# One adder convolution, 32 channels a group: merged corners put on four quads, a seventh VectorE buffer, input without border rows

## The chip, the cores and the metric

One Trainium2 chip, one core (core 0) of it. The metric is the device time of one execution in microseconds; the times given are those of 3 runs, and of one further execution under the profiler.

## The reference, cut to what matters

Two layers work on an image batch of shape (32, 128, 28, 28) in float32. The first is a residual block of two "shift + adder" convolutions, and takes nearly all of the time:

```python
def adder_conv(x, w):                      # out = -sum |patch - weight|, 3x3, pad 1
    patches = conv_general_dilated_patches(x, (3, 3), (1, 1), padding=[(1, 1), (1, 1)])
    return lax.map(lambda wc: -jnp.sum(jnp.abs(p - wc[None, :, None]), axis=1), wf)

out = adder_conv(shift_conv(x, w_shift1), w_add1)      # shift_conv: an ordinary 3x3 convolution,
out = relu(batchnorm(out, bn1_gamma, bn1_beta))        # weights rounded to powers of two
out = adder_conv(shift_conv(out, w_shift2), w_add2)
x = relu(batchnorm(out, bn2_gamma, bn2_beta) + residual)
```

The second layer turns each image into 784 tokens and runs a causal linear attention and a top-2 mixture of 8 experts over them.

## The kernel before, in words

`build` (L1410) calls `adder_layer` (L130) twice, a batch-norm scale after each, and then `token_layer`. An adder layer works on 8 chunks of 4 images. Of a chunk, `y` holds the shift convolution, 128 input channels on the partitions and 3136 pixels (112 rows of 28, the rows of the four images interleaved).

An output channel needs, for each of nine taps (NW, N, NE, WEST, MID, EAST, SW, S, SE), the sum over input channels of |y - w| on a shifted window. One instruction of an engine makes such a tile in SBUF, at most 3136 pixels a partition (3024 for a tap on an edge, 2916 on a corner): ScalarE by Abs (L465), or VectorE as max(y, w) (L380), for |y - w| = 2 max(y, w) - y - w; what lacks is added by `planes`. TensorE sums over the partitions with a weight strip whose one column is -1 or -2 (L582). It takes four output channels at once, one in each group of 32 columns: a **quad** is four tiles, and its matmuls go bank by bank over 7 PSUM banks of 448 pixels.

A channel is one step of the output index: four output channels, nine taps each. It has only 8 quads, since in each group one corner tile is **merged**: VectorE makes the tile of a neighbouring tap (`MERGED`, L34), and then adds max(y, w) of the corner into the part of it that the corner covers (L389, SCALAR_TENSOR_TENSOR). A table `CHANNEL` (L39) says for each of the eight quads the tap of each group and who makes the tile: a is ScalarE, v VectorE, m VectorE with a merged corner. A chunk is 32 channels, 256 quads, 480 ScalarE and 544 VectorE tiles; the order of each engine's work follows from the table alone.

```python
MERGED = ((N, NW), (WEST, NW), (EAST, NE), (N, NE))
CHANNEL = (
    ((N, N, N, N), "maam"),
    ((MID, MID, MID, MID), "avva"),
```

Within a quad VectorE makes the merged bases first, then the plain tiles, then the corners, each corner behind a semaphore of its base (L374 to L390). Tiles lie in two rings, 5 buffers of ScalarE and 6 of VectorE (`ACT_SLOTS`, `DVE_SLOTS`, L27). A buffer comes free when TensorE has finished the quad that read it: `freed_by` (L124) gives the quad, and L379 and L464 wait for it. TensorE waits for all four tiles of a quad (L577, L578).

Two more things share the engines. While a chunk is summed, the shift convolution of the next one goes through TensorE in 7 pieces of nine taps, one tap matmul (L559) ahead of every second or third quad of some channels, and ScalarE keeps its results (L441, L446). At the end of a chunk the sums are copied out of PSUM, banks 0, 2, 4, 6 by ScalarE (L476) and 1, 3, 5 by VectorE (L396), and `open_sums` (L588) writes the `planes` term into each bank anew (L595) before the next chunk's first quad. `results_out` puts these copies behind the first tiles of the next chunk: ahead of tile `ACT_AHEAD` = 3 and `DVE_AHEAD` = 4. In the last chunk of a layer there is no next convolution.

Of the kernel before, what the change touches and what calls it, by code (L numbers as in the profile page):

```python
# [5 lines left out]
F32 = mybir.dt.float32  # L6
# [123 lines left out]
def adder_layer(nc, name, chunks, load_chunk, norm, w_shift, w_add, store, stats_out):  # L130
# [4 lines left out]
    with ctx:  # L135
        def sb(n, shape, dt=F32):
            return ctx.enter_context(nc.sbuf_tensor(f"{name}_{n}", shape, dt))
# [29 lines left out]
        out_rows = xin[:, IMGS:IMGS + ROWS, :]  # L167
        out_now = out_rows.rearrange("p r w -> p (r w)")
# [114 lines left out]
        @block.sync  # L283
        def _(sp):
            def spread_sums(c):
                sp.wait_ge(sum_kept, BANKS * (c + 1))
                for tap in range(TAPS):
                    (r0, r1), (c0, c1) = rows_within(tap), cols_within(tap)
                    sp.dma_start(plane(TAPS + tap)[:, r0:r1, c0:c1], window(plane(SUM_ROW), tap)).then_inc(planes_in, 16)

            sp.dma_start(wraw, w_shift).then_inc(weights_in, 16)
            sp.dma_start(wadd_flat, w_add).then_inc(weights_in, 16)
            sp.sem_inc(stored, 16 * store.dmas)
            load_chunk(sp, out_rows, 0, input_in)
# [10 lines left out]
            load_chunk(sp, out_rows, 1, input_in)  # L305

            def chunk_io(c, parity, more):
                if more or parity == 0:
                    spread_sums(c + 1)
                sp.wait_ge(act_kept, (c + 2) * N_ACT_BANKS)  # L310
                sp.sem_inc(passed, 1)
                sp.wait_ge(dve_kept, (c + 2) * N_DVE_BANKS)
                store(sp, out_now, c, stored)
                if more:
                    sp.wait_ge(stored, 16 * store.dmas * (c + 2))
                    sp.sem_inc(passed, 1)
                    sp.wait_ge(counted, BANKS * (c + 2))
                    load_chunk(sp, out_rows, c + 2, input_in)

            over_chunks(sp, lambda c, parity, more: chunk_io(c, parity, not isinstance(c, int)))  # L320
            sp.wait_ge(stored, 16 * store.dmas * (chunks + 1))

        @block.gpsimd
        def _(pool):
            pool.memset(xin[:, 0:IMGS, :], 0.0).then_inc(cleared, 1)
            pool.memset(xin[:, IMGS + ROWS:, :], 0.0).then_inc(cleared, 1)
            pool.memset(ones[:], 1.0).then_inc(cleared, 1)
            pool.memset(strip[:], 0.0).then_inc(cleared, 1)
            pool.memset(tap_strip[:], 0.0).then_inc(cleared, 1)
            pool.memset(ones_row, 1.0).then_inc(cleared, 1)  # L330
# [3 lines left out]
            pool.wait_ge(cleared, 9)  # L334
# [173 lines left out]
        def _(pe):  # L508
# [25 lines left out]
            def piece(ps, row0):  # L534
                for tap in (MID,) + tuple(t for t in range(TAPS) if t != MID):
                    last = pe.matmul(piece_out(ps, tap), wq[:, tap, :], piece_in(tap, row0), start=(tap == MID), stop=(tap == SE),  # L536
                                     skip_group_check=True)
# [931 lines left out]
```

## Time and profile before

| what | value |
|---|---|
| median of 3 runs | 26051.5 us (26048.82 to 26055.19) |
| profiled execution, own time | 26056.41 us |
| its span, first to last instruction | 26054.6 us |
| TensorE matmul (PE) busy | 24134.2 us, 93% |
| VectorE (DVE) busy | 22511.7 us, 86% |
| ScalarE (ACT) busy | 21534.7 us, 83% |
| mean granted TensorE clock | 0.956 |

Busy time of TensorE counts matmuls that overlap in the array once, and its ends are modelled; so what bounds the kernel is read from the waits, and from the steps between the starts of quads. The granted clock is 1 at 2.4 GHz and 0.5 at 1.2 GHz.

### The profile page before, as it was taken

Reading aid. Unit: us, or ns where it says so; the run is one execution under the profiler, and the core shown is the slowest. Engines: PE = TensorE matmul, PEld = TensorE weight load, DVE = VectorE, ACT = ScalarE, POOL = GpSimd, SP = SyncE. Lnnn points to the kernel's source line nnn. Section 1 sums busy time; section 2 is a strip of 40 time slices with the busy share of each in tenths; the row PEclk is TensorE's granted clock in tenths of the full one; section 3 lists DMA queues with packets and bytes.
Section 4 is the critical chain, followed back from the end, with each engine's and each line's share of the span. In section 5 each row is a group of like instructions: output and inputs, shape, how many; then the busy total and the mean of one; then the engine's idle time right before and its main releaser. Section 6 shows DMA issues by size and latency. Waiting matters only on the chain. (4 is left out here: it accounts for less than half of the span.)

```text
span 26054.6 us, 523492 instructions
## 1 busy us (share of the span) xinstructions
PE 24134.2 (93%) x239444; PEld 8958.5 (34%) x239444; DVE 22511.7 (86%) x14754; ACT 21534.7 (83%) x9419; POOL 142.3 (1%) x181
## 2 busy tenths in 40 slices
PE   9999999999999999998999999999999999999898
PEld 3333333333333333333333333333333333333466
DVE  7888888888888888897888888888888888889766
ACT  7888888888888888887888888888888888888633
POOL 0000000000000000000000000000000000000000
PEclk9999999999999999999999999999999999999899
DMA  0000000000000000000000000000000000000000
GB/s 8 1 6 1 7 1 1 6 1 6 1 6 1 1 6 1 4 1 11 1 1 6 1 6 1 4 4 1 7 1 6 1 3 5 1 4 1 14 26 24
DMA packets 264857, 127.31 MB, mean 5 GB/s; under 512 B 246504, under 2 KB 247792, under 8 KB 260720
## 3 DMA queue, kind: packets, MB, share of 16 engines
q1 hardware_dynamic: 262768, 95.01, 2.4%
q8 instruction: 1854, 30.38, 0.5%
q14 instruction: 235, 1.93, 0.0%
HBM read 54.56 MB, written 38.54 MB: 4 GB/s over the span
## 5 line engine op out<-in xcount | busy, mean ns | idle before, releaser
L465 ACT ACTIVATE l_act_ring<-l_y,l_wadd 128x3024 f32<-128x3024 f32 (+2 forms) x7680 | 20829.4, 2787 | 3322.8 <-PE l_psum L582 3319.6
L582 PE MATMUL l_psum<-l_dve_ring,l_strip 128*32 128x448 f32 (+2 forms) x121856 | 21650.1, 538 | 1523.8 <-DVE l_dve_ring L389 1523.8
L582 PE MATMUL l_psum<-l_act_ring,l_strip 128*32 128x448 f32 (+2 forms) x107520 | 21693.4, 539 | 0.0
L380 DVE TENSOR_SCALAR l_dve_ring<-l_y,l_wadd 128x3024 f32<-128x3024 f32 (+2 forms) x8704 | 15030.7, 1779 | 2936.5 <-PE l_psum L582 2818.3
L582 PEld LDWEIGHTS l_psum<-l_dve_ring,l_strip 128*32 128x32 f32 x121856 | 7114.4, 112 | 8927.3 <-issue 6831.6
L582 PEld LDWEIGHTS l_psum<-l_act_ring,l_strip 128*32 128x32 f32 x107520 | 7062.8, 113 | 6623.1 <-issue 6481.3
L389 DVE SCALAR_TENSOR_TENSOR l_dve_ring<-l_y,l_wadd,l_dve_ring 128x2916 f32<-128x2916 f32 x2048 | 6614.8, 3251 | 0.0
L559 PE MATMUL l_psum<-l_xin,l_wq 128*128 128x432 f32 (+1 forms) x1764 | 883.3, 582 | 0.0
L1161 ACT ACTIVATE t_scaled<-t_psum,t_gate 112x128 f32<-112x128 f32 x896 | 256.3, 370 | 393.7 <-PE t_psum L1288 393.7
L1059 DVE SCALAR_TENSOR_TENSOR t_t<-t_psum,t_gate,t_t 112x128 f32<-112x128 f32 x896 | 313.5, 350 | 297.5 <-PE t_psum L1288 273.6
L1288 PE MATMUL t_psum<-t_w_expert,t_norm_b_ch 128*112 128x512 f32 x896 | 437.4, 611 | 93.4 <-ACT t_scaled L1161 61.2
L559 PEld LDWEIGHTS l_psum<-l_xin,l_wq 128*128 128x128 f32 x1764 | 262.2, 188 | 553.9 <-issue 553.9
L595 PE MATMUL l_psum<-l_planes,l_planes_w 18*128 18x448 f32 x224 | 166.2, 914 | 131.4 <-DVE l_xin L396 109.6
L1299 PE MATMUL t_psum<-t_ident,t_scaled 112*128 112x112 f32 x1792 | 262.3, 290 | 0.0
L1299 PEld LDWEIGHTS t_psum<-t_ident,t_scaled 112*128 112x128 f32 x1792 | 222.0, 195 | 24.8 <-issue 1.6
L1288 PEld LDWEIGHTS t_psum<-t_w_expert,t_norm_b_ch 128*112 128x112 f32 x896 | 142.1, 178 | 224.2 <-issue 149.3
L1120 ACT COPY t_t_tok<-t_psum 112x896 f32<-112x896 f32 x32 | 29.0, 906 | 177.2 <-PE t_psum L1217 177.2
L1233 PE MATMUL t_psum<-t_norm_a_ch,t_w_qkv 128*128 128x448 f32 (+1 forms) x256 | 147.4, 745 | 1.0 <-ACT t_norm_a_ch L1125 1.0
L595 PEld LDWEIGHTS l_psum<-l_planes,l_planes_w 18*128 18x128 f32 x224 | 66.2, 308 | 219.6 <-DVE l_xin L396 119.7
L650 POOL MEMSET bn_half<- 128x1 f32 x2 | 0.2, 100 | 24486.4 <-POOLq L135 24486.4
L498 ACT ACTIVATE l_y<-l_psum 128x448 f32<-128x448 f32 x14 | 7.6, 544 | 147.4 <-PE l_psum L536 147.4
L1125 ACT COPY t_out_ch<-t_psum 128x448 f32<-128x448 f32 x64 | 28.0, 488 | 117.0 <-PE t_psum L1301 117.0
(145 smaller groups left out, 3089.4 us busy)
## 6 DMA issues: line engine op xcount, KB each, us to landing
l_xin<-x SPq DMA_DIRECT2D x32, 392.0 KB, 7.5
kept<-l_xin SPq DMA_DIRECT2D x8, 1568.0 KB, 5.1
l_xin<-kept SPq DMA_DIRECT2D x8, 1568.0 KB, 6.5
kept<-l_xin SPq DMA_DIRECT2D x32, 392.0 KB, 17.1
t_conv_in<-kept SPq DMA_DIRECT2D x32, 392.0 KB, 3.1
t_x_in<-x SPq DMA_DIRECT2D x32, 392.0 KB, 3.7
out<-t_out_ch SPq DMA_DIRECT2D x32, 392.0 KB, 2.4
l_act_ring<-w_shift SPq DMA_DIRECT2D x2, 576.0 KB, 3.9
```

The costliest lines, as they stand in the source:

```text
L380: made = dve.tensor_scalar(tile, window(y[parity], tap), w_of(g, j, tap), None, ALU.max)
L389: dve.scalar_tensor_tensor(part, window(y[parity], corner), w_of(g, j, corner), part, ALU.max, ALU.add).then_inc(dve_tiles, 1)
L465: act.activation(tile_of(act_ring, ACT_SLOT[t], tap), window(y[parity], tap), ACT.Abs, bias=w_of(g, j, tap), scale=-1.0).then_inc(act_tile ...
L559: last = pe.matmul(piece_out(piece_ps, tap[n]), wq[:, tap[n], :], piece_in(tap[n], k * BANK_ROWS), start=(n == 0), stop=(n == TAPS - 1), s ...
L582: done = pe.matmul(bank_out(g, tap, b), pick(j, 0 if maker == "a" else 1), bank_in(tile, tap, b), start=False, stop=False, skip_group_chec ...
L595: pe.matmul(dist[:, b, :], planes_w[:, :], planes[0:2 * TAPS, b * BANK_PIX:(b + 1) * BANK_PIX], start=True, stop=False, skip_group_check=True)
L1059: dve.scalar_tensor_tensor(t3[:, t, :], psum[0:TT, EXPERTS + 1, (e - ACT_E) * C:(e - ACT_E + 1) * C], gate[:, t, e:e + 1], src[:, t, :], A ...
L1120: act.copy(t_tok[:, :, :], by_tokens(T01)).then_inc(t_tok_ready, 1)
L1161: last = act.activation(scaled[:, t, e, :], psum[0:TT, EXPERTS, e * C:(e + 1) * C], ACT.Identity, bias=0.0, scale=gate[:, t, e:e + 1])
L1233: last = pe.matmul(ps, w_qkv[:, s, :], norm_a_ch[:, at], start=True, stop=True)
L1288: pe.matmul(psum[0:TT, EXPERTS + half, :], norm_b_ch[:, cols(t)], w_expert[:, half * PER_BANK * C:(half + 1) * PER_BANK * C], start=True, ...
L1299: pe.matmul(ch_tile(B67, t), scaled[:, t, e, :], ident[0:TT, 0:TT], start=False, stop=False)
```

## The change

The table is written anew: the merged corners sit on the quads N (group 0), WEST (1), EAST (2) and MID (3), one in each, where two sat on N before; the base of group 3 is MID instead of N. The corners' quads move to second, fourth and sixth place. The counts for a channel stay: 15 ScalarE tiles, 17 VectorE tiles, 4 corners. VectorE's ring has 7 buffers, and ScalarE's copies at the end of a chunk stand ahead of its tile 2 instead of 3. The space comes from `xin`, which loses its two border rows (4 image rows each, with their two memsets); so the tap matmuls of the shift convolution leave out the rows beyond the image, in the first and the last bank, and from one statistics buffer that both layers use. Lines of the changed kernel are smaller by 4 in `adder_layer` (L380 becomes L376, L389 L385, L396 L392).

```diff
-ACT_SLOTS, DVE_SLOTS = 5, 6
-ACT_AHEAD, DVE_AHEAD = 3, 4
+ACT_SLOTS, DVE_SLOTS = 5, 7
+ACT_AHEAD, DVE_AHEAD = 2, 4
-MERGED = ((N, NW), (WEST, NW), (EAST, NE), (N, NE))
+MERGED = ((N, NW), (WEST, NW), (EAST, NE), (MID, NE))
...
-    ((N, N, N, N), "maam"),
+    ((N, N, N, N), "mvaa"),
...
-        xin = sb("xin", [C, HP * IMGS, W])
+        xin = sb("xin", [C, ROWS, W])
...
-        def piece_in(tap, row0):
-            c0, c1 = cols_within(tap)
-            left = tap % 3 - 1
-            return xin[:, row0 + tap // 3 * IMGS:row0 + tap // 3 * IMGS + BANK_ROWS, c0 + left:c1 + left]
+        def piece_in(tap, b):
+            (r0, r1), (c0, c1) = bank_rows(tap, b), cols_within(tap)
+            up, left = (tap // 3 - 1) * IMGS, tap % 3 - 1
+            return xin[:, r0 + up:r1 + up, c0 + left:c1 + left]
...
-            pool.memset(xin[:, 0:IMGS, :], 0.0).then_inc(cleared, 1)
-            pool.memset(xin[:, IMGS + ROWS:, :], 0.0).then_inc(cleared, 1)
...
-        nc.sbuf_tensor("stats1", [C, chunks * BANKS, 6], F32) as stats1,
-        nc.sbuf_tensor("stats2", [C, chunks * BANKS, 6], F32) as stats2,
+        nc.sbuf_tensor("stats", [C, chunks * BANKS, 6], F32) as stats,
```

VectorE's own order in the first channel of a chunk, before. 3024 elements are edge taps, 3136 MID, 2916 corners; a row with x2 or x3 is that many tiles of one size, over the end of a quad too.

```order
L380 TENSOR_SCALAR l_dve_ring<-l_y,l_wadd 128x3024 x2
L389 SCALAR_TENSOR_TENSOR l_dve_ring<-l_y,l_wadd,l_dve_ring 128x108x27 x2
L380 TENSOR_SCALAR l_dve_ring<-l_y,l_wadd 128x3136 x2
L380 TENSOR_SCALAR l_dve_ring<-l_y,l_wadd 128x3024 x2
L389 SCALAR_TENSOR_TENSOR l_dve_ring<-l_y,l_wadd,l_dve_ring 128x2916
L380 TENSOR_SCALAR l_dve_ring<-l_y,l_wadd 128x2916 x2
L380 TENSOR_SCALAR l_dve_ring<-l_y,l_wadd 128x3024 x2
L389 SCALAR_TENSOR_TENSOR l_dve_ring<-l_y,l_wadd,l_dve_ring 128x2916
L380 TENSOR_SCALAR l_dve_ring<-l_y,l_wadd 128x2916 x2
L380 TENSOR_SCALAR l_dve_ring<-l_y,l_wadd 128x3024 x3
L380 TENSOR_SCALAR l_dve_ring<-l_y,l_wadd 128x2916 x2
```

The same place in the changed kernel:

```order
L376 TENSOR_SCALAR l_dve_ring<-l_y,l_wadd 128x3024 x2
L385 SCALAR_TENSOR_TENSOR l_dve_ring<-l_y,l_wadd,l_dve_ring 128x108x27
L376 TENSOR_SCALAR l_dve_ring<-l_y,l_wadd 128x2916 x3
L376 TENSOR_SCALAR l_dve_ring<-l_y,l_wadd 128x3024
L385 SCALAR_TENSOR_TENSOR l_dve_ring<-l_y,l_wadd,l_dve_ring 128x2916
L376 TENSOR_SCALAR l_dve_ring<-l_y,l_wadd 128x2916 x3
L376 TENSOR_SCALAR l_dve_ring<-l_y,l_wadd 128x3024 x2
L385 SCALAR_TENSOR_TENSOR l_dve_ring<-l_y,l_wadd,l_dve_ring 128x2916
L376 TENSOR_SCALAR l_dve_ring<-l_y,l_wadd 128x2916 x2
L376 TENSOR_SCALAR l_dve_ring<-l_y,l_wadd 128x3136 x2
L385 SCALAR_TENSOR_TENSOR l_dve_ring<-l_y,l_wadd,l_dve_ring 128x108x27
L376 TENSOR_SCALAR l_dve_ring<-l_y,l_wadd 128x3024 x2
```

The two corners that followed each other in the first quad are now one in the first and one in the seventh; seven tiles have 3024 elements instead of nine, and eight 2916 instead of six. In the third quad the corner follows its own base at once.

VectorE at the turn from one chunk to the next, from the new chunk's first tile to its first copy out of PSUM (REGISTER_ALU and ISA rows set up waits and addresses), before:

```order
L380 TENSOR_SCALAR l_dve_ring<-l_y,l_wadd 128x3024 x2
L388 ISA
L389 SCALAR_TENSOR_TENSOR l_dve_ring<-l_y,l_wadd,l_dve_ring 128x108x27
L388 REGISTER_ALU
L389 SCALAR_TENSOR_TENSOR l_dve_ring<-l_y,l_wadd,l_dve_ring 128x108x27
L380 TENSOR_SCALAR l_dve_ring<-l_y,l_wadd 128x3136
L379 REGISTER_ALU
L380 TENSOR_SCALAR l_dve_ring<-l_y,l_wadd 128x3136
L393 REGISTER_ALU
L395 ISA
L396 COPY l_xin<-l_psum 128x448
```

and in the changed kernel:

```order
L376 TENSOR_SCALAR l_dve_ring<-l_y,l_wadd 128x3024 x2
L384 ISA
L385 SCALAR_TENSOR_TENSOR l_dve_ring<-l_y,l_wadd,l_dve_ring 128x108x27
L375 REGISTER_ALU
L376 TENSOR_SCALAR l_dve_ring<-l_y,l_wadd 128x2916 x2
L389 REGISTER_ALU
L391 ISA
L392 COPY l_xin<-l_psum 128x448
```

One corner fewer stands ahead of the copies, and the two plain tiles are shorter.

## Rows read from the trace of the kernel before

**Rows 1.** Spans and granted TensorE clock, whole execution

```profile
core 0: 26054.6 us, clock 0.956
```

**Rows 2.** Windows: stretch us, PE, PEld, DVE, ACT, POOL busy, PEclk, DMA share, GB/s

```profile
109.20:10766.80 10657.60, 9947.59 (x101431) 3470.61 (x101430) 9387.47 (x4767) 9171.23 (x3486) 0.00 (x0) 0.96 0.02 3
6195.06:7717.40 1522.34, 1421.05 (x14491) 489.73 (x14490) 1341.51 (x682) 1310.18 (x498) 0.00 (x0) 0.96 0.02 4
10766.80:12236.66 1469.86, 1361.15 (x14337) 497.41 (x14336) 1322.35 (x673) 1284.52 (x478) 0.00 (x0) 0.95 0.01 1
...
12355.24:23013.83 10658.59, 9948.57 (x101432) 3470.62 (x101431) 9387.67 (x4767) 9190.69 (x3493) 0.00 (x0) 0.96 0.03 3
23013.83:24487.10 1473.27, 1364.56 (x14337) 498.06 (x14336) 1322.63 (x673) 1284.53 (x478) 0.00 (x0) 0.94 0.02 2
```

**Rows 3.** Waits, whole execution: who waited for whom, us in total, times, longest

```profile
ACT l_act_ring L465 <- PE l_psum L582: 3319.6, 1393, 19.5
DVE l_dve_ring L380 <- PE l_psum L582: 2818.3, 1574, 12.5
PE l_psum L582 <- DVE l_dve_ring L389: 1523.8, 496, 5.4
```

**Rows 4.** Windows, quad by quad, of a channel without taps: N, MID, corner, SE

```profile
11272.99:11279.70 6.71, 6.71 (x56) 2.32 (x60) 6.71 (x5) 2.24 (x1) 0.00 (x0) 0.75 0.00 1
11279.70:11284.96 5.26, 5.26 (x60) 1.89 (x56) 5.26 (x4) 5.00 (x2) 0.00 (x0) 1.00 0.01 3
...
11290.04:11294.93 4.89, 4.89 (x60) 1.89 (x56) 4.89 (x3) 4.89 (x3) 0.00 (x0) 1.00 0.01 3
...
11309.98:11318.51 8.53, 5.09 (x61) 1.79 (x54) 8.28 (x4) 8.25 (x4) 0.00 (x0) 0.93 0.00 0
```

**Rows 5.** Timeline of DVE, then PE, end of that channel: start us, us

```profile
11279.69 3.25 DVE L389 SCALAR_TENSOR_TENSOR l_dve_ring<-l_y,l_wadd,l_dve_ring 128x2916 f32<-128x2916 f32 x1
11282.86 6.79 DVE L380 TENSOR_SCALAR l_dve_ring<-l_y,l_wadd 128x2916 f32<-128x2916 f32 x4
...
11310.23 1.80 DVE L380 TENSOR_SCALAR l_dve_ring<-l_y,l_wadd 128x3024 f32<-128x3024 f32 x1 [1.63 <-PE l_psum L582]
11311.94 6.42 DVE L389 SCALAR_TENSOR_TENSOR l_dve_ring<-l_y,l_wadd,l_dve_ring 128x2916 f32<-128x2916 f32 x2
...
11318.51 0.74 PE L582 MATMUL l_psum<-l_dve_ring,l_strip 128*32 128x336 f32 x1 [3.44 <-DVE l_dve_ring L389]
```

**Rows 6.** Groups by shape, whole execution: count, busy us, mean ns, idle before

```profile
L380 DVE TENSOR_SCALAR l_dve_ring<-l_y,l_wadd 128x3024 f32<-128x3024 f32 x4608 | 8121.8, 1792 | 1939.2 <-PE l_psum L582 1821.0 <-ACT l_y L498 98.2
...
L389 DVE SCALAR_TENSOR_TENSOR l_dve_ring<-l_y,l_wadd,l_dve_ring 128x2916 f32<-128x2916 f32 x2048 | 6614.8, 3251 | 0.0
L380 DVE TENSOR_SCALAR l_dve_ring<-l_y,l_wadd 128x2916 f32<-128x2916 f32 x3072 | 5241.0, 1735 | 997.3 <-PE l_psum L582 997.3
...
L380 DVE TENSOR_SCALAR l_dve_ring<-l_y,l_wadd 128x3136 f32<-128x3136 f32 x1024 | 1848.8, 1848 | 0.0
```

**Rows 7.** Timeline of ACT in that channel: 13 tiles without a gap

```profile
11279.95 34.89 ACT L465 ACTIVATE l_act_ring<-l_y,l_wadd 128x3024 f32<-128x3024 f32 x13 [4.72 <-PE l_psum L582]
```

**Rows 8.** Windows: a WEST quad without, and one with, a convolution tap behind it

```profile
6301.66:6306.74 5.08, 5.08 (x61) 1.68 (x57) 5.08 (x4) 5.08 (x3) 0.00 (x0) 1.00 0.01 3
6350.35:6356.46 6.11, 6.11 (x62) 2.01 (x55) 6.10 (x4) 5.86 (x3) 0.00 (x0) 1.00 0.00 0
```

**Rows 9.** Timeline of DVE, then PE, at the turn of a chunk

```profile
6171.86 3.50 DVE L380 TENSOR_SCALAR l_dve_ring<-l_y,l_wadd 128x3024 f32<-128x3024 f32 x2 [1.69 <-PE l_psum L582]
6175.27 6.42 DVE L389 SCALAR_TENSOR_TENSOR l_dve_ring<-l_y,l_wadd,l_dve_ring 128x2916 f32<-128x2916 f32 x2
...
6185.13 1.68 DVE L396 COPY l_xin<-l_psum 128x448 f32<-128x448 f32 x3
...
6185.81 9.32 PE L595 MATMUL l_psum<-l_planes,l_planes_w 18*128 18x448 f32 x12 [7.84 <-DVE l_xin L396]
```

**Rows 10.** Windows: a stretch of that turn

```profile
6180.21:6200.69 20.48, 14.88 (x48) 5.38 (x52) 13.18 (x9) 3.48 (x2) 0.00 (x0) 0.50 0.19 79
```

More of the change, by code:

```diff
@@ L26 @@
 PER_GROUP = C // GROUPS
-ACT_SLOTS, DVE_SLOTS = 5, 6
-ACT_AHEAD, DVE_AHEAD = 3, 4
+ACT_SLOTS, DVE_SLOTS = 5, 7
+ACT_AHEAD, DVE_AHEAD = 2, 4
 NW, N, NE, WEST, MID, EAST, SW, S, SE = range(TAPS)
-MERGED = ((N, NW), (WEST, NW), (EAST, NE), (N, NE))
+MERGED = ((N, NW), (WEST, NW), (EAST, NE), (MID, NE))
 CHANNEL = (
-    ((N, N, N, N), "maam"),
-    ((MID, MID, MID, MID), "avva"),
-    ((WEST, WEST, WEST, WEST), "amva"),
-    ((NE, NE, NW, NW), "vava"),
+    ((N, N, N, N), "mvaa"),
+    ((NE, NE, NW, NW), "vvav"),
+    ((WEST, WEST, WEST, WEST), "amaa"),
+    ((SW, SW, SW, SW), "avvv"),
     ((EAST, EAST, EAST, EAST), "vama"),
-    ((SW, SW, SW, SW), "avav"),
-    ((S, S, S, S), "vavv"),
-    ((SE, SE, SE, SE), "avav"),
+    ((SE, SE, SE, SE), "vaav"),
+    ((MID, MID, MID, MID), "avam"),
+    ((S, S, S, S), "avva"),
 )
@@ L166, in adder_layer @@
         side_rows = [dve_ring[0:1, 1 + i, :] for i in range(2)]
-        out_rows = xin[:, IMGS:IMGS + ROWS, :]
-        out_now = out_rows.rearrange("p r w -> p (r w)")
+        out_now = xin[:].rearrange("p r w -> p (r w)")
         psum = ctx.enter_context(nc.psum_tensor(f"{name}_psum", [C, 8, 512], F32))
@@ L203, in adder_layer @@
         W_STEPS = 10
-        N_CLEARED = 15
+        N_CLEARED = 13
         EDGE_DMAS = 13
@@ L236, in bank_in, with piece_out @@
             return tile[:, r0 - first:r1 - first, :]
-        def piece_in(tap, row0):
-            c0, c1 = cols_within(tap)
-            left = tap % 3 - 1
-            return xin[:, row0 + tap // 3 * IMGS:row0 + tap // 3 * IMGS + BANK_ROWS, c0 + left:c1 + left]
-        def piece_out(ps, tap):
-            c0, c1 = cols_within(tap)
-            return rows_of(ps)[:, :, c0:c1]
+        def piece_in(tap, b):
+            (r0, r1), (c0, c1) = bank_rows(tap, b), cols_within(tap)
+            up, left = (tap // 3 - 1) * IMGS, tap % 3 - 1
+            return xin[:, r0 + up:r1 + up, c0 + left:c1 + left]
+        def piece_out(ps, tap, b):
+            (r0, r1), (c0, c1) = bank_rows(tap, b), cols_within(tap)
+            return rows_of(ps)[:, r0 - b * BANK_ROWS:r1 - b * BANK_ROWS, c0:c1]
         def plane(row):
@@ L293, in _ @@
             sp.sem_inc(stored, 16 * store.dmas)
-            load_chunk(sp, out_rows, 0, input_in)
+            load_chunk(sp, xin[:, :, :], 0, input_in)
             sp.wait_ge(cleared, N_CLEARED)
@@ L304, in _ @@
             spread_sums(0)
-            load_chunk(sp, out_rows, 1, input_in)
+            load_chunk(sp, xin[:, :, :], 1, input_in)
             def chunk_io(c, parity, more):
@@ L317, in chunk_io @@
                     sp.wait_ge(counted, BANKS * (c + 2))
-                    load_chunk(sp, out_rows, c + 2, input_in)
+                    load_chunk(sp, xin[:, :, :], c + 2, input_in)
             over_chunks(sp, lambda c, parity, more: chunk_io(c, parity, not isinstance(c, int)))
@@ L333, in _ @@
                 pool.memset(row, 0.0).then_inc(cleared, 1)
-            pool.wait_ge(cleared, 9)
+            pool.wait_ge(cleared, 7)
             for row, col in zip(side_rows, (0, W - 1)):
@@ L532, in _, with piece @@
             last.then_inc(planes_w_made, 1)
[L534 to L537, printed above, removed]
+            CONV_TAPS = (MID,) + tuple(t for t in range(TAPS) if t != MID)
+            def piece(ps, b):
+                for tap in CONV_TAPS:
+                    last = pe.matmul(piece_out(ps, tap, b), wq[:, tap, :], piece_in(tap, b), start=(tap == MID),
+                                     stop=(tap == CONV_TAPS[-1]), skip_group_check=True)
                 last.then_inc(piece_done, 1)
@@ L547, in _ @@
             for b in range(BANKS):
-                piece(dist[:, b, :], b * BANK_ROWS)
+                piece(dist[:, b, :], b)
             for b in range(BANKS):
@@ L554, in next_piece @@
             def next_piece(c, k, n):
-                tap = (MID,) + tuple(t for t in range(TAPS) if t != MID)
+                tap = CONV_TAPS[n]
                 if n == 0:
@@ L558, in next_piece @@
                     pe.wait_ge(sum_kept, BANKS * (c + 1) + k)
-                last = pe.matmul(piece_out(piece_ps, tap[n]), wq[:, tap[n], :], piece_in(tap[n], k * BANK_ROWS), start=(n == 0),
+                last = pe.matmul(piece_out(piece_ps, tap, k), wq[:, tap, :], piece_in(tap, k), start=(n == 0),
                                  stop=(n == TAPS - 1), skip_group_check=True)
@@ L1425, in build @@
     ):
-        adder_layer(nc, "l1", chunks, ImageLoads(x), None, w_shift1, w_add1, ChunkStore(kept1), stats1)
-        batch_norm_scale(nc, "bn1", stats1, gamma1, beta1, bn1[:, 0:1], bn1[:, 1:2])
+        adder_layer(nc, "l1", chunks, ImageLoads(x), None, w_shift1, w_add1, ChunkStore(kept1), stats)
+        batch_norm_scale(nc, "bn1", stats, gamma1, beta1, bn1[:, 0:1], bn1[:, 1:2])
         adder_layer(nc, "l2", chunks, ChunkLoad(kept1), (bn1[:, 0:1], bn1[:, 1:2]), w_shift2, w_add2,
-                    ImageStores(kept2), stats2)
-        batch_norm_scale(nc, "bn2", stats2, gamma2, beta2, bn2[:, 0:1], bn2[:, 1:2])
+                    ImageStores(kept2), stats)
+        batch_norm_scale(nc, "bn2", stats, gamma2, beta2, bn2[:, 0:1], bn2[:, 1:2])
         token_layer(nc, images, image_of(kept2), image_of(x.rearrange("n c h w -> n c (h w)")), bn2[:, 0:1],
```

1 line of the change is left out of this document (removed).

## The prediction

> **What bounds the kernel now.** First the spans: 26,054.6 us with a mean granted clock of 0.956 [rows 1]. Then the windows by stage [rows 2]: the two adder layers fill all but 26,054.6 - 10,657.60 - 1,469.86 - 10,658.59 - 1,473.27 = 1,795.3 us, which the change leaves alone (starts of the layers, batch norm, token layer). A chunk with a next convolution takes (10,657.60 + 10,658.59) / 14 = 1,522.6 us, a last one 1,470 to 1,473. In such a chunk VectorE is busy for 1,341.5 us and ScalarE for 1,310.2: neither fills it, and neither does TensorE. So I read the waits [rows 3]: the two makers wait for TensorE (3,319.6 and 2,818.3 us, buffers not yet free), and TensorE waits for VectorE's corner, 1,523.8 us in 496 waits, about one to each of the 512 channels.
>
> Quad by quad [rows 4] the place is plain: MID takes 5.26 us, a corner 4.89, an edge quad 5.08 [rows 8], all at clock 1.00; but SE lasts 8.53, since the quad N behind it isn't ready, and N then takes 6.71 at a clock of 0.75, of which 6.71 x 0.25 = 1.68 us are lost to the clock at half (1.2 GHz). The cause is in the order of buffers [rows 5]. N has two merged bases. Going back six VectorE tiles from the second of them one comes to the first S tile, so its buffer is free only when S has been summed: it starts at 11,310.23, 0.25 us after SE does. Behind it come 1.71 us for this base and 6.42 for two corners, to 11,318.36, and TensorE starts at 11,318.51, after 3.44 us of idleness. A channel loses 3.44 + 1.68 = 5.12 us. At the turn of a chunk it is worse [rows 9]: VectorE makes both bases, both corners and two MID tiles before its copies, TensorE waits 7.84 us for the first of them, and the clock stays at 0.50 for 20.48 us [rows 10], over the opening of the sums and most of the first quad.
>
> **What the change does, part by part.**
>
> *TensorE's own need* is nearly unchanged. A channel is 6.71 x 0.75 = 5.03 for N, 5.26 for MID, three edges and three corners at 5.08 and 4.89: 40.20 us (with 5.12 lost 45.32, against 45.52 in the sum of that channel's windows, so the method holds to 0.2). 32 channels: 1,286.4. A convolution tap costs 6.11 - 5.08 = 1.03 [rows 8], 63 of them 64.9; now that no wait hides any of them I count all. The rows left out at the border shorten 6 of the 63 by a quarter of their columns, under 2 us a chunk: nothing. Opening the sums took 9.25 us for six banks at half clock [rows 9], from 6,185.81 to the first quad at 6,195.06: 1.54 a bank, so 10.8 for seven at half and 5.4 at full clock. I take 8, because the long wait ahead of it goes but the rows don't show what the opening alone does to the clock. Need of a chunk: 1,286.4 + 64.9 + 8 = 1,359.3.
>
> *VectorE's need.* Four tiles in a row took 6.79 us [rows 5], where their own times, 2 x 1.735 + 2 x 1.792 [rows 6], make 7.05: each overlaps the next by 0.09. So a tile costs 1.70 (edge), 1.65 (corner), 1.76 (MID), and a merged corner 3.17 (11,279.69 to 11,282.86). After: 7 x 1.70 + 8 x 1.65 + 2 x 1.76 + 4 x 3.17 = 41.3, against 41.4 before. On WEST the corner follows its own base at once; it loses the overlap and waits for a semaphore: at least 0.09, at most 0.34 (with the 0.25 of a TensorE release); I take 0.13, the nearer end, since it is one engine's own signal. A chunk stays at about 1,341.5 us, a last chunk at 32 x 41.4 = 1,326, and about 3 us for the first fill.
>
> *ScalarE's need.* 13 tiles without a gap take 34.89 us, 2.68 each [rows 7]. Two of fifteen grow from 2,916 to 3,024 elements, by 4%: 0.2 us a channel, 1,310.2 + 6.4 = 1,317 a chunk.
>
> *The wait.* With seven buffers and the new table I go back seven VectorE tiles from each tile of a quad. For N's second tile that is the first SE tile, free when MID begins, two quads (10 us) before N; WEST's is the first S tile, free at the start of N; EAST's are corner tiles, free at the start of WEST; MID's are SW tiles, free at the start of EAST. Every release comes nearly 10 us ahead of need, and the longest job behind one is MID's, 2 x 1.76 + 3.17 + 0.25 = 6.9. So no buffer holds TensorE up, and only the total counts: VectorE 1,341.5 under TensorE's 1,359.3. VectorE's own waits for TensorE shrink to what these differ by. ScalarE keeps five buffers; its tightest place is WEST with three tiles, where the third buffer is free only at the start of the corner quad, 4.89 us before WEST: 0.25 + 2.7 leave 1.9 us. N, EAST, MID and S have one such tile each, with about as much. What comes late next, if anything, is therefore a ScalarE tile of WEST, on the occasions when ScalarE has just served the convolution. What that leaves TensorE to wait, no row shows: at least 0, at most about 1 us a channel, a third of today's wait. I take 0.2, because the slack stays above 1.5: 6.4 us a chunk. With the wait the halved stretch behind it goes, 1.68 us a channel.
>
> *The turn.* VectorE now makes two bases, one corner and two corner-sized tiles ahead of the copies, 2 x 1.70 + 3.17 + 2 x 1.65 = 9.9 us instead of 13.3, and all four tiles have their buffers by the start of the last quad, 5.08 us before its end; so the 7.84 us go. Some half clock may remain in the first quad: between 0 and 2.8 us (the 5.6 us from 6,195.06 to 6,200.69 at half [rows 10]); I take 3 with rounding up. That ScalarE's copies move ahead by one tile only brings them earlier, and queues nothing on TensorE's path.
>
> *The rest.* Two memsets fewer on GpSimd and one statistics buffer lie in the layers' starts, where VectorE's work on the weights comes first: nothing; if that cover were gone, they are two instructions a layer.
>
> **The sum.** A chunk: 1,359.3 + 6.4 + 3 = 1,368.7. A last chunk: VectorE bounds it, 1,329. Span: 1,795.3 + 14 x 1,368.7 + 2 x 1,329 = 23,615. The profiled execution's own time is 1.8 above its span, and the median 4.9 below that time, so the forecast for the median is 23,612, rounded **23,615 us**, 9.4% less.
>
> Here a page speaks against one term. The granted clock is 0.956 over the whole span [rows 1], so half clock takes 0.044 x 26,054.6 = 1,146 us, and my sum returns 512 x 1.68 = 860 of it and some 75 at the turns. The Trainium skill, TensorE: Matmul & The Clock Gate, part 1 (the HAM clock gate), advises not to fit the ramp of the clock, as its penalty is below 1% of a typical span. By that at most 261 us would come back, and the estimate would be 24,290; the trace disagrees, 4.4% against 1%.
>
> **The rivals.**
> - *A short wait and its half clock stay.* The three engines' needs are within 3.2% (1,359, 1,342, 1,317), and whatever delays a maker by more than its slack comes back each channel. For it: 512 equal channels repeat any fault. Against: 1.5 us of slack everywhere. With 1 us and 1.68 in each channel: 23,615 + 448 x 2.48 + 64 x 1.7 = 24,835.
> - *The clock still falls once a channel*, though the waits are short, as the taps break the stream of quads. For: half clock also stands over the opening, where TensorE works. Against: quads with taps run at 1.00 [rows 8]. 23,615 + 860 = 24,475. The Trainium skill's figure above belongs to this case, with its 24,290.
> - *Slower.* TensorE's loss now sits at one quad; the change could cut it into several. It decides from (1,522.6 - 1,359.3) / 32 = 5.1 us a channel. Its place is ScalarE's late buffers on WEST, EAST and MID: three waits of 0.3 us, each with a halved stretch of 1.68, are 5.9 us a channel. Chunks of 1,549 and last ones of 1,519: 26,520. Against: one wait now brings one such stretch, a wait of 0.3 has none shown.
> - *The change doesn't do what it says*: the seventh buffer falls out of turn, as 544 tiles are not a multiple of seven, and N waits as before: 26,050. Against: only the last twelve of 544 tiles use six buffers.
>
> **Chances.** The forecast's case 0.81; a short wait 0.07; clock alone 0.08; slower 0.03; nothing 0.01. The range covers the first case by its bounds: below, no waits, an opening at full clock: 14 x 12 + 12 less, 23,435; above, 1 us of wait a channel without half clock (+358) and the opening at half (+39): 24,012; so 23,420 to 24,050. Faster by over 0.2% (52 us, about what a measurement of this kernel can tell) 0.96, within it 0.01, slower 0.03.
>
> **What would show it.** Right: TensorE's wait for VectorE's corner falls from 1,523.8 to under 150 us; N takes 5.1 us at clock 1.00; the mean clock rises to about 0.99 in the layers; PE steps of 8.5 are gone; VectorE is busy over 97% of a chunk; the wait for the copies at the turn falls under 2 us. Wrong: a wait on ScalarE's tiles at WEST, channels over 44 us, or a clock that stays near 0.96.

## The result, and the profile after

The changed kernel takes **23752.3 us** (median of 4 runs, 23748.96 to 23756.38), the kernel before 26053.35 in the same series: a ratio of 0.9117, 95% interval 0.9101 to 0.9133, 8.8% less. The forecast was 23,615, with a range of 23,420 to 24,050.

Span and clock (beside [rows 1]), the page's busy time of each engine, and from the view of waits the three that answer to [rows 3] and the one for ScalarE, of the whole execution:

```profile
core 0: 23753.1 us, clock 0.989
```

```profile
PE 23326.9 (98%) x239444; PEld 9000.7 (38%) x239444; DVE 22393.8 (94%) x14754; ACT 21611.5 (91%) x9419; POOL 141.8 (1%) x177
```

```profile
ACT l_act_ring L461 <- PE l_psum L580: 936.7, 1200, 12.4
DVE l_dve_ring L376 <- PE l_psum L580: 642.8, 613, 13.0
...
PE l_psum L580 <- DVE l_dve_ring L385: 74.1, 80, 1.3
...
PE l_psum L580 <- ACT l_act_ring L461: 44.4, 133, 2.3
```

TensorE's wait for VectorE's corner has gone from 1,523.8 us to 74.1, and both makers wait for TensorE much less: VectorE 642.8 instead of 2,818.3 us, ScalarE 936.7 instead of 3,319.6.

Windows of the changed kernel: the seven full chunks and the last one of each layer (beside [rows 2]), then pieces of the turn from the third to the fourth chunk and of the fourth chunk's tenth channel (N, SW, MID, S) and eleventh (NE, WEST, SW with a tap behind it), beside [rows 4, 8, 10]. Columns as in [rows 2].

```profile
107.28:9760.06 9652.78, 9615.68 (x101431) 3443.33 (x101431) 9338.38 (x4767) 9203.78 (x3486) 0.00 (x0) 1.00 0.02 4
9760.06:11087.61 1327.55, 1296.94 (x14337) 551.78 (x14336) 1313.62 (x674) 1290.56 (x478) 0.00 (x0) 1.00 0.01 1
...
11203.87:20861.34 9657.47, 9612.77 (x101432) 3437.21 (x101431) 9338.82 (x4766) 9223.56 (x3493) 0.00 (x0) 1.00 0.03 4
20861.34:22190.02 1328.68, 1298.07 (x14337) 552.16 (x14336) 1314.76 (x675) 1290.63 (x479) 0.00 (x0) 1.00 0.03 2
...
4231.19:4242.44 11.25, 10.14 (x19) 3.86 (x15) 11.21 (x9) 9.28 (x6) 0.00 (x0) 0.61 0.34 143
4242.44:4249.97 7.53, 7.53 (x59) 2.27 (x61) 0.29 (x1) 0.00 (x0) 0.00 (x0) 0.67 0.01 2
...
4629.07:4634.17 5.10, 5.10 (x57) 1.84 (x60) 5.07 (x3) 5.10 (x2) 0.00 (x0) 1.00 0.00 0
4644.14:4649.04 4.90, 4.90 (x61) 1.81 (x56) 4.90 (x3) 4.65 (x2) 0.00 (x0) 1.00 0.01 3
4659.02:4664.31 5.29, 5.29 (x63) 1.87 (x62) 5.29 (x4) 5.29 (x3) 0.00 (x0) 1.00 0.01 3
4664.31:4669.54 5.23, 5.23 (x62) 1.81 (x58) 5.23 (x4) 5.18 (x4) 0.00 (x0) 1.00 0.00 0
...
4674.64:4680.48 5.84, 5.59 (x61) 2.39 (x54) 5.84 (x4) 5.84 (x4) 0.00 (x0) 1.00 0.00 0
4680.48:4685.58 5.10, 5.10 (x57) 1.93 (x61) 5.10 (x4) 5.10 (x2) 0.00 (x0) 1.00 0.01 3
4685.58:4691.54 5.96, 5.96 (x63) 2.06 (x55) 5.96 (x4) 5.82 (x4) 0.00 (x0) 1.00 0.00 0
```

A full chunk takes (9,652.78 + 9,657.47) / 14 = 1,379.3 us instead of 1,522.6, a last one 1,328 instead of 1,472. N takes 5.10 us at clock 1.00 where it took 6.71 at 0.75, and S, now the quad ahead of it, 5.23: the step of 8.5 is gone. What is left at half clock is the turn: the opening of the sums, 11.25 us at 0.61, and the first quad, 7.53 at 0.67 (the two rows from 4231.19 on). The timeline of that turn, beside [rows 9], VectorE and then TensorE:

```profile
4226.30 3.25 DVE L385 SCALAR_TENSOR_TENSOR l_dve_ring<-l_y,l_wadd,l_dve_ring 128x2916 f32<-128x2916 f32 x1
4229.46 3.38 DVE L376 TENSOR_SCALAR l_dve_ring<-l_y,l_wadd 128x2916 f32<-128x2916 f32 x2
4232.76 1.68 DVE L392 COPY l_xin<-l_psum 128x448 f32<-128x448 f32 x3
...
4231.30 1.01 PE L593 MATMUL l_psum<-l_planes,l_planes_w 18*128 18x448 f32 x2
4233.43 9.08 PE L593 MATMUL l_psum<-l_planes,l_planes_w 18*128 18x448 f32 x12 [1.11 <-DVE l_xin L392]
```

TensorE waits 1.11 us for the first copy instead of 7.84; the opening itself still takes 9.08 us for six banks.

### The profile page after: what moved, and what is told of

Same layout as the page of the kernel before. It is cut to its first block and busy times, and to the rows that moved or that the text cites. A ratio compares the mean times of both kernels' runs of the same rounds, so it can differ in the third digit from the quotient of the medians.

```text
span 23753.1 us, 523506 instructions
## 1 busy us (share of the span) xinstructions
PE 23326.9 (98%) x239444; PEld 9000.7 (38%) x239444; DVE 22393.8 (94%) x14754; ACT 21611.5 (91%) x9419; POOL 141.8 (1%) x177
## 5 line engine op out<-in xcount | busy, mean ns | idle before, releaser
L461 ACT ACTIVATE l_act_ring<-l_y,l_wadd 128x3024 f32<-128x3024 f32 (+2 forms) x7680 | 20905.9, 2798 | 956.1 <-PE l_psum L580 936.7
L580 PE MATMUL l_psum<-l_dve_ring,l_strip 128*32 128x432 f32 (+3 forms) x121856 | 20940.9, 523 | 87.7 <-DVE l_dve_ring L385 74.1
L580 PE MATMUL l_psum<-l_act_ring,l_strip 128*32 128x432 f32 (+3 forms) x107520 | 20887.4, 526 | 39.8 <-ACT l_act_ring L461 39.8
L376 DVE TENSOR_SCALAR l_dve_ring<-l_y,l_wadd 128x2916 f32<-128x2916 f32 (+2 forms) x8704 | 14908.2, 1770 | 739.0 <-PE l_psum L580 642.8
L580 PEld LDWEIGHTS l_psum<-l_act_ring,l_strip 128*32 128x32 f32 x107520 | 6829.9, 110 | 6843.0 <-issue 6614.4
L580 PEld LDWEIGHTS l_psum<-l_dve_ring,l_strip 128*32 128x32 f32 x121856 | 6957.4, 110 | 6486.5 <-issue 5693.8
L385 DVE SCALAR_TENSOR_TENSOR l_dve_ring<-l_y,l_wadd,l_dve_ring 128x2916 f32<-128x2916 f32 x2048 | 6658.8, 3251 | 18.1
L1294 PEld LDWEIGHTS t_psum<-t_gate_t,t_bias_expert 56*128 56x128 f32 x448 | 67.4, 188 | 115.6 <-issue 104.5
```

The lines of the kernel that those rows point to most:

```text
L376: made = dve.tensor_scalar(tile, window(y[parity], tap), w_of(g, j, tap), None, ALU.max)
L385: dve.scalar_tensor_tensor(part, window(y[parity], corner), w_of(g, j, corner), part, ALU.max, ALU.add).then_inc(dve_tiles, 1)
L461: act.activation(tile_of(act_ring, ACT_SLOT[t], tap), window(y[parity], tap), ACT.Abs, bias=w_of(g, j, tap), scale=-1.0).then_inc(act_tile ...
L580: done = pe.matmul(bank_out(g, tap, b), pick(j, 0 if maker == "a" else 1), bank_in(tile, tap, b), start=False, stop=False, skip_group_chec ...
L1294: pe.matmul(ch_tile(B67, t), bias_expert[:, t * C:(t + 1) * C], gate_t[:, :], start=True, stop=False)
```

## Experiments

The theory of the prediction: N's second base got its buffer one quad late, a long wait in each channel and the halved stretch behind it followed, and nothing takes their place. Its rivals: short waits stay and bring the half clock, the clock falls once a channel by itself, or the change only cuts one wait into several. One question more is whether the table, the buffer or only both together remove the wait.

**The table alone**, with six buffers:

```diff
-ACT_SLOTS, DVE_SLOTS = 5, 7
+ACT_SLOTS, DVE_SLOTS = 5, 6
```

> The changed kernel with six VectorE buffers instead of seven: the new table alone. Theory A (each of the two remedies alone takes the long wait away): going back six tiles from N's second tile one comes to SE, free when MID begins, two quads ahead of N, as with seven; so TensorE's wait for VectorE's corners stays under 300 us in all, the mean clock near 0.99, and the time is 23,700 to 23,950 us. Theory B (the seventh buffer carries the gain, the new table only moves the corners): the waits return at a thousand us or more, with half clock behind them, and the time is 25,500 to 26,000.

Measured: 23849.9 us, ratio 0.9154 (0.9138 to 0.9169), clock 0.988. The wait for the corner is 113.2 us. The table alone brings nearly everything. Counting the buffers back shows why: six tiles back from N's second tile is the second SE tile, seven back the first, so the same quad frees both; the same holds for WEST (both tiles of the quad S), EAST (two of the quad NE) and MID (two of SW). With the table the seventh buffer is still worth some 0.4% (0.9154 against 0.9117): in its trace TensorE waits 39 us less for corners (74.1 instead of 113.2), 25 less for the copies at the turns (15.6 instead of 40.5) and 10 less for ScalarE.

**The buffer alone**, with the old table and `ACT_AHEAD` = 3:

```diff
-MERGED = ((N, NW), (WEST, NW), (EAST, NE), (MID, NE))
+MERGED = ((N, NW), (WEST, NW), (EAST, NE), (N, NE))
...
-    ((N, N, N, N), "mvaa"),
+    ((N, N, N, N), "maam"),
```

> The changed kernel with the table, the merged pairs and ScalarE's ahead count of before: the seventh buffer alone (and the input without border rows). Theory A (each remedy alone takes the long wait away): going back seven from N's second base one comes to an SW tile, free when S begins, 9.97 us ahead of N, and the job behind it is 0.25 + 1.71 + 6.42 = 8.4 us; 1.6 us of slack. The time is 23,700 to 24,000; at the turns VectorE still makes both corners of N ahead of its copies, 3 to 4 us more at each of 14 turns than in the changed kernel. Theory B' (the new table carries the gain): the 3.4 us wait before N stays in most channels, 25,500 or more.

Measured: 23821.1 us, ratio 0.9141 (0.9125 to 0.9156), clock 0.986. Its waits of TensorE:

```profile
PE l_psum L580 <- DVE l_dve_ring L385: 97.6, 90, 2.2
PE l_psum L593 <- DVE l_xin L392: 85.8, 14, 6.1
```

So either part removes the wait in the channels, and the two do not add up: with either, N's second tile has its buffer a quad (5 us) earlier. The table also takes one of the two corners off N; which of its two effects does it, this pair of runs does not show, and the run with five buffers below does. What this kernel lacks against the whole change is the turn: with two corners ahead of the copies TensorE waits 6.1 us there, 85.8 in 14 turns, against 15.6 after the whole change.

**The input without border rows alone**, in the kernel before (its `piece_in` changed as there, the two memsets gone):

```diff
-        xin = sb("xin", [C, HP * IMGS, W])
+        xin = sb("xin", [C, ROWS, W])
```

> Neither the table nor the seventh buffer: only the input without border rows, the shorter tap matmuls and the shared statistics buffer. All theories: the time of before, 26,020 to 26,060 us, since 6 of 63 taps lose a quarter of their columns (under 2 us in each of 14 chunks), partly hidden under the wait. A gain of over 100 us would mean that these parts carry some of what I put down to the table and the buffer.

Measured: 26015.3 us, ratio 0.9983 (0.9973 to 0.9992), TensorE's wait for the corner 1526.2 us as before. That is 5 us under the expected range. The gain of 46 us is 3.3 a chunk, above what the shorter taps were priced at (under 2); what the rest is was not followed up.

**Five buffers with the new table**: does a short wait cost a halved stretch?

```diff
-ACT_SLOTS, DVE_SLOTS = 5, 7
+ACT_SLOTS, DVE_SLOTS = 5, 5
```

> The changed kernel with five VectorE buffers: the new table with buffers that come free late. Going back five, EAST's second tile is free one quad (4.89 us) ahead of EAST, and 0.25 + 3.41 + 3.17 = 6.8 us of work stand behind it; MID's likewise, 0.25 + 3.52 + 3.17 = 6.9; WEST and N one tile and one corner, 5.2 us. So waits of about 1.9, 2.0, 0.4 and 0.1 us less what the overlap gives, some 3.5 us a channel in short pieces where before it was 3.44 in one. Theory A (the clock falls only behind a long wait): the granted clock stays over 0.98 and the time is about 23,750 + 512 x 3.5 = 25,550. Rival C (short waits cost half clock too, the rival that could have ended slower than before): the clock falls below 0.95 and the time goes past 26,050, up to 27,300 with two halved stretches of 1.68 us a channel.

Measured: 25712.6 us, ratio 0.9867 (0.9851 to 0.9884), clock 0.981. Its wait for the corner, and its windows WEST to MID of one channel (behind the fourth, SE, stands one of the sums over the next chunk's input, L564):

```profile
PE l_psum L580 <- DVE l_dve_ring L385: 1530.9, 1449, 3.1
```

```profile
5002.28:5007.38 5.10, 5.10 (x57) 1.84 (x60) 4.89 (x3) 3.43 (x3) 0.00 (x0) 1.00 0.00 0
5007.38:5014.35 6.97, 5.08 (x60) 1.69 (x53) 6.72 (x4) 6.72 (x3) 0.00 (x0) 1.00 0.01 2
5014.35:5019.45 5.10, 5.10 (x57) 1.86 (x60) 3.24 (x2) 4.13 (x2) 0.00 (x0) 1.00 0.00 0
5019.45:5026.54 7.09, 5.81 (x63) 1.93 (x55) 6.84 (x4) 6.84 (x3) 0.00 (x0) 1.00 0.00 0
5026.54:5031.83 5.29, 5.29 (x57) 1.85 (x61) 5.06 (x3) 4.20 (x2) 0.00 (x0) 1.00 0.01 3
```

```profile
PE 23814.8 (93%) x239444; PEld 8964.5 (35%) x239444; DVE 22508.4 (88%) x14754; ACT 21666.6 (84%) x9419; POOL 141.6 (1%) x177
```

(The last row is the page's busy time of each engine.) TensorE waits as long in total as before, 1,531 against 1,524 us, but in 1,449 pieces of 1.06 us on average instead of 496 of 3.07, and in the channel shown the quads behind them run at clock 1.00 (5.10 and 5.29). In the changed kernel TensorE is busy for 23,326.9 us, in the one before for 24,134.2, 807 more, and here for 488 more. So a short wait costs at most 488 / 1,449 = 0.34 us of longer matmuls, where the rivals (a short wait with its half clock; the slower case) priced 1.68. The clock explains less than half of it: it takes 0.019 x 25,711.9 = 489 us here and 0.011 x 23,753.1 = 261 in the changed kernel, 228 more, and what makes up the other 260 was not followed up. Short waits are not free, and some do bring a half clock, but the rivals' price falls. Theory A has the clock right (over 0.98) and is 160 us too low.

The same run tells what the table does for N. Behind MID of the channel shown come S and N, windows and then VectorE:

```profile
5031.82:5037.09 5.27, 5.26 (x60) 1.69 (x52) 5.01 (x3) 4.96 (x3) 0.00 (x0) 1.00 0.00 0
5037.09:5042.19 5.10, 5.10 (x56) 1.86 (x60) 4.89 (x3) 5.10 (x3) 0.00 (x0) 1.00 0.01 3
```

```profile
5032.08 1.79 DVE L376 TENSOR_SCALAR l_dve_ring<-l_y,l_wadd 128x3024 f32<-128x3024 f32 x1 [0.48 <-PE l_psum L580]
5033.79 3.25 DVE L385 SCALAR_TENSOR_TENSOR l_dve_ring<-l_y,l_wadd,l_dve_ring 128x2916 f32<-128x2916 f32 x1
```

N's second tile starts 0.26 us after S does, one quad ahead of N, as late as in the kernel before (0.25 us after SE). But one corner stands behind it instead of two, and the quad ahead of N takes 5.27 us instead of 8.53. So one corner less on N is enough by itself; the earlier buffer is the other remedy.

The remaining runs look for the 138 us by which the forecast was too low. Each changes one thing in the changed kernel.

**Statistics ahead.** In one chunk TensorE was seen to wait 4.0 us for a VectorE tile where the second channel begins, behind VectorE's seven statistics:

```diff
-                tiles(c + 1, 1 - parity, 0, HEAD, lambda: results(c))
-                statistics(c)
+                tiles(c + 1, 1 - parity, 0, HEAD, lambda: (results(c), statistics(c)))
```

> The changed kernel with one edit: VectorE's seven statistics of a finished chunk stand right behind its copies out of PSUM, where it now idles 7.49 us for TensorE, instead of behind the whole first channel. Theory A (the 4.0 us that TensorE waits for VectorE's tile once a chunk, where the second channel begins, come from the statistics in front of that tile): the wait goes, 14 x 4.0 = 56 us, so about 23,696 us, ratio to before about 0.9096; the wait of TensorE for VectorE's plain tiles at that place below 1 us. Theory B (VectorE has lost that time already at the turn, and anything moved ahead only makes its next tiles late): the wait turns up in the first channel instead, and the time stays within 20 us of 23,752.

Measured: 23731.9 us, ratio 0.9109 (0.9096 to 0.9121): 20 us less, not 56. Theory A was built on one chunk. A wait of that size exists only at the third and fifth chunk of the first layer, and one of 2.3 us at those of the second. There, in the timelines of the changed kernel, VectorE's corner for N, the last of its work for that quad, and then TensorE's first matmul of N:

```profile
2900.98 3.25 DVE L385 SCALAR_TENSOR_TENSOR l_dve_ring<-l_y,l_wadd,l_dve_ring 128x2916 f32<-128x2916 f32 x1
...
2907.97 0.48 PE L580 MATMUL l_psum<-l_dve_ring,l_strip 128*32 128x336 f32 x2 [3.96 <-DVE l_dve_ring L376]
```

VectorE had ended its last part of N at 2,904.2 and ScalarE its last tile of N at 2,903.4, so 3.7 us before TensorE began all four tiles were ready, and the tile named can't have held it. It is the place where the program's loop over pairs of chunks jumps back on TensorE; the step from S to N is 9.22 us there, and 5.53 in the fourth chunk, which comes without a jump:

```profile
2898.74:2907.96 9.22, 5.27 (x60) 1.56 (x52) 9.22 (x6) 9.22 (x4) 0.00 (x0) 1.00 1.34 131
4280.08:4285.61 5.53, 5.25 (x63) 1.56 (x55) 5.53 (x4) 5.53 (x3) 0.00 (x0) 1.00 1.02 134
```

With the statistics moved it is 5.08 without a jump and still 6.8 to 7.1 with one. So at this place the statistics cost about 0.5 us a chunk and add to the jump. A wait of 1.3 us for EAST's corner in the second channel of eight chunks goes as well, and new ones for ScalarE's tiles (0.3 and 1.9 us) take back a part. The jump as the cause of the rest is inferred from its place, and no run took the loop away.

**The opening over 128 rows**, 110 of them zero:

```diff
-        planes = sb("planes", [SUM_ROW + 1, PIX])
-        planes_w = sb("planes_w", [2 * TAPS, C])
+        planes = sb("planes", [C, PIX])
+        planes_w = sb("planes_w", [C, C])
...
-                    pe.matmul(dist[:, b, :], planes_w[:, :], planes[0:2 * TAPS, b * BANK_PIX:(b + 1) * BANK_PIX],
+                    pe.matmul(dist[:, b, :], planes_w[:, :], planes[:, b * BANK_PIX:(b + 1) * BANK_PIX],
```

> The changed kernel with one edit: the matmuls that open the sums run over 128 rows of planes and weights, 110 of them zero, instead of 18; the result is the same and so is the number of columns. Theory A (the clock falls over the opening because of what these matmuls are, with 18 of 128 rows, and not because of a wait of 1.1 us ahead of them): the opening runs at a clock near 1.00, its seven banks take some 5.5 to 6 us instead of 10 to 11, the first quad behind it about 5.1 instead of 6.4; 14 times 4 to 8 us, so 23,640 to 23,700 us. Theory B (the clock falls because TensorE waits for copies there): the clock of the turn stays near 0.5 to 0.7, and the time within 15 us of 23,752.

Measured: 23672.9 us, ratio 0.9086 (0.9074 to 0.9098), 79 us less than the changed kernel. Its windows of the opening and of the first quad, then TensorE's timeline of the opening:

```profile
4216.03:4222.97 6.94, 5.84 (x18) 2.50 (x15) 6.91 (x7) 6.94 (x6) 0.00 (x0) 1.00 0.41 174
4222.97:4228.07 5.10, 5.10 (x57) 1.85 (x60) 4.59 (x2) 2.34 (x1) 0.00 (x0) 1.00 0.21 84
```

```profile
4216.14 1.02 PE L594 MATMUL l_psum<-l_planes,l_planes_w 128*128 128x448 f32 x2
4218.26 4.78 PE L594 MATMUL l_psum<-l_planes,l_planes_w 128*128 128x448 f32 x12 [1.10 <-DVE l_xin L393]
```

The wait for the copies is the same 1.1 us, and so is bank 0 (1.02 and 1.01 us, two records a matmul), yet the clock is 1.00, six banks take 4.78 us instead of 9.08, and the first quad 5.10 instead of 7.53. So the half clock over the opening did not come from a wait but from matmuls over 18 of 128 rows (theory A).

**Taps in threes**:

```diff
-TAP_AT = tuple(5 * n // 2 for n in range(TAPS))
+TAP_AT = tuple(n // 3 * 8 for n in range(TAPS))
```

> The changed kernel with one edit: the nine taps of a piece of the next convolution go ahead of quads in three groups of three, instead of singly ahead of every second or third quad. A tap alone lengthens a quad's step by 1.03 us. Theory A (a part of that is paid at each change between the quads' 32-column groups and a tap over the full array): three in a row cost less than 3.1 us, down to some 2.3 at 0.75 each, 14 x 63 x 0.1 to 0.28 = 90 to 250 us less, 23,500 to 23,660 us. Theory B (each tap costs its 1.03 wherever it stands): 23,752 within 25 us. Theory C (three taps in a row make makers wait for a buffer, and they lack that time later): waits of TensorE for tiles above 300 us in all, and slower than 23,780.

Measured: 23558.0 us, ratio 0.9042 (0.9030 to 0.9055), 194 us less. A corner quad with three taps behind it, and these taps:

```profile
4641.69:4649.13 7.44, 7.44 (x66) 2.81 (x58) 7.44 (x5) 7.30 (x4) 0.00 (x0) 1.00 0.00 0
```

```profile
4646.71 2.50 PE L557 MATMUL l_psum<-l_xin,l_wq 128*128 128x448 f32 x6
```

Three cost 7.44 - 4.90 = 2.54 us, 0.85 each, where one alone costs 1.03 to 1.07. With 7 x 3 groups and some 0.6 us saved in each, 14 chunks give about 175 us; measured 194, and waits for tiles did not grow (the corner's 74.0, ScalarE's 44.0). The Trainium skill, TensorEngine Tiling (Array Packing), Tiling Modes, says that changing the tiling mode drains TensorE. It gives no price; this run fits it, with some 0.2 to 0.3 us more for each lone tap between quads, but shows the price and not what it is paid for.

**All three together**:

> The changed kernel with the three edits of the runs before together: statistics behind the copies, the opening over 128 rows, taps in groups of three. If the gains are independent: 23,752 less 56, less 50 to 110, less 90 to 250, so 23,340 to 23,560 us, ratio to before 0.896 to 0.904. VectorE's 1,335 us a chunk and ScalarE's 1,315 are the floor: a chunk can't fall below about 1,340. If VectorE becomes the bound first, the waits of TensorE for VectorE's corner, 74 us now, grow past 200 us, and the sum of the gains is not reached.

Measured: **23449.3 us**, ratio 0.9001 (0.8988 to 0.9013), the fastest version, 10.0% below the kernel before and 1.3% below the changed one. The single gains, 20.4 + 79.4 + 194.3 = 294 us, add up (303). A chunk of it:

```profile
4177.15:5533.97 1356.82, 1353.14 (x14491) 499.42 (x14490) 1335.91 (x683) 1310.34 (x499) 0.00 (x0) 1.00 0.02 4
```

VectorE is busy 1,335.91 of 1,356.82 us: the chunk is only 1.6% longer than VectorE's work now. A part of that is a wait for ScalarE's tiles at WEST, 6.5 us a chunk as in the changed kernel (next section), which none of the three edits touches.

## Why the prediction was right, step by step

- **The cause.** Right: a buffer freed one quad late. The corner's wait fell to 74.1 us (forecast under 150), N to 5.10 us at clock 1.00, the wait at the turn to 1.1 (forecast under 2). The two kernels with one part each show that the cause was named rightly, and more: each part alone was enough, and the run with five buffers that the two corners on N mattered as much as the late buffer.
- **The clock comes back with the wait.** Right: 1.00 in both adder layers, 0.989 over all. With the clock from 0.956 to 0.989, the time that half clock costs goes from 0.044 x 26,054.6 = 1,146 us to 0.011 x 23,753.1 = 261, some 885 us back (860 + 75 in the sum). The Trainium skill, TensorE: Matmul & The Clock Gate, part 1, gives below 1% of a typical span for the ramp of the clock; the 885 us are 3.4% of this span, in which three of four N quads ran below clock 1.00, and the measurement decides.
- **Last chunks, VectorE-bound.** 1,329 forecast, 1,327.6 and 1,328.7 measured; of the 74.1 us, about 60 are here, in waits of 1.3 us at most.
- **Full chunks.** 1,368.7 forecast, 1,379.3 measured: 10.6 x 14 = 148 us, more than the whole miss (the last chunks give back 2, what lies outside 9). The steps from quad to quad, as means over the 14 full chunks, tell where:
  - *Waits for ScalarE at WEST*: 6.4 forecast, 6.5 measured, and in the place that was named, "on the occasions when ScalarE has just served the convolution". Seven times a chunk NE takes 5.83 us instead of 4.90 (the row from 4674.64 on). In the lines below ScalarE works without a pause, keeps a sum (L442), and ends WEST's third tile at 4,680.35, 0.13 us before TensorE starts. The view of waits counts only 0.25 us of such a step and so 2.0 in the fourth chunk; the modelled ends of the matmuls ahead cover the rest. The place was reasoned; that 0.2 us a channel came out so near, out of a range from 0 to 1, was luck.
  - *The channels behind the turn*: nothing forecast, 3.9 us a chunk measured, from the last quad of the first channel to the third channel. This is the largest piece, 54 us. It holds the jump and the statistics (1.2), EAST's corner (0.9, the row of 6.39 below against 4.90, with VectorE 1.3 us late) and ScalarE's tiles. The sum took the needs of a whole chunk, and that VectorE and ScalarE are late just behind the turn had no term in it.
  - *The opening*: 8 + 3 forecast. Where the text took 8 against the row at half clock (10.8), the row was right: the steps give 9.3 to 11.3 for the opening and 1.3 to 2.8 more for the first quad, 12.5 together as a mean, 1.5 a chunk more than forecast. I tied the clock to the wait ahead; the run over 128 rows shows that it hung on the matmuls.
  - *The seven sums over the next chunk's input* (L564) were not counted. One of them starts beside MID's own matmuls, at 4,659.01 below; MID then takes 5.29 us instead of 5.26 and S 5.23 instead of 5.08, so a sum costs some 0.2 us, 1.3 a chunk. They are in the trace of before as well, in no row that I had picked.
  - *The taps* came out as forecast (64.9; 64.8 measured), the quads at 1,287.9 for 1,286.4. The rest, some 2.4 us, is spread over steps longer by little.
- **"VectorE busy over 97%"** came out as 9,338.4 / 9,652.8 = 96.7%: a chunk is 10 us longer, and VectorE is busy for 1,334.1 us in it instead of 1,341.5.
- **The rivals.** The clock of 1.00 in the layers contradicts the one in which it falls once a channel by itself; the kernel with five buffers contradicts the price of 1.68 us at each short wait, on which the first and the slower one rest; and the waits of 0.9 us at WEST stand in the changed kernel with no half clock behind them (5.10 at 1.00, the row from 4680.48 on). The whole change does what it says.

Lines of the changed kernel for the readings above: ScalarE, then TensorE's start of WEST; the window of SW ahead of EAST and EAST's start; a sum beside MID, and the group of all sums (two records a matmul):

```profile
4668.93 0.53 ACT L442 ACTIVATE l_planes<-l_psum 1x448 f32<-1x448 f32 x1
4669.49 13.49 ACT L461 ACTIVATE l_act_ring<-l_y,l_wadd 128x2916 f32<-128x2916 f32 x5
4677.55 2.80 ACT L461 ACTIVATE l_act_ring<-l_y,l_wadd 128x3024 f32<-128x3024 f32 x1
...
4680.48 0.55 PE L580 MATMUL l_psum<-l_act_ring,l_strip 128*32 128x432 f32 x1 [0.25 <-ACT l_act_ring L461]
```

```profile
4300.67:4307.06 6.39, 5.08 (x60) 1.75 (x52) 6.39 (x4) 6.24 (x4) 0.00 (x0) 1.00 0.01 3
...
4307.06 0.55 PE L580 MATMUL l_psum<-l_dve_ring,l_strip 128*32 128x432 f32 x1 [1.31 <-DVE l_dve_ring L385]
```

```profile
4659.01 0.54 PE L564 MATMUL l_psum<-l_y,l_ones 128*32 128x448 f32 x1
4659.02 0.56 PE L580 MATMUL l_psum<-l_dve_ring,l_strip 128*32 128x448 f32 x1
...
L564 PE MATMUL l_psum<-l_y,l_ones 128*32 128x448 f32 x196 | 89.7, 539 | 0.0
```

(The third ScalarE row is the fourth of the five tiles of the second.)

## What to carry to other kernels

In a ring of buffers, count back from each tile to the one whose quad frees its buffer: a table that moves the heavy jobs apart can do what another buffer does, and the one that also shortens the work ahead of a turn does more. A sum of needs over a whole stage misses that engines are late just behind a turn: here that was 3.9 of the 10.6 us a chunk by which it was too low. When a step is longer than its neighbours, look for what ended last before the next one; the wait's own row can show a quarter of it (0.25 of 0.93 us). A wait seen in one chunk is no wait of every chunk: count it over the whole execution before it is multiplied.

## What was not expected of the hardware

- Matmuls over 18 of 128 rows left the granted clock at 0.61 over the opening, with a wait of 1.1 us; over 128 rows, mostly zeros, the same columns ran at 1.00, and the six banks took 4.78 us instead of 9.08.
- In the channel shown a wait of 1.89 us left the clock at 1.00 in the quad behind it (five buffers); one of 3.44 us [rows 5] was followed by a quad at 0.75. The same idle time in pieces a third as long cost 488 us of longer matmuls instead of 807.
- A tap over the full array between quads of 32-column tiles costs 1.03 us alone and 0.85 in a row of three.
- A wait is put down to an engine even where that engine had finished 3.7 us earlier; only its own timeline shows it.
- A sum's matmul over one group of 32 columns (two records of 539 ns) lengthens the steps around it by some 0.2 us only: it starts at 4,659.01, MID's first matmuls beside it at 4,659.02.
